# First pass over edges: rows of 128, edge numbers copied across partitions by DMA, and four wide products a step

## The edit

The 0/1 matrix and its matmuls, the ring of banks and the 26 products of 512 columns are gone. SyncE now issues ten DMAs a step that read rows of the edge table in DRAM and write each row into many partitions: 2 into `ES2` (128 partitions x 2048 numbers, 1.0 MB), 4 into `EV4` (128 x 3072, 1.6 MB) and 4 into `ES4` (128 x 1024, 0.5 MB). ScalarE spreads the gathered node rows so that each scalar stands twice and each component of a vector four times, TensorE turns them in 16 transposes a step (8 before), and VectorE makes one product of 2048 and three of 3072 columns. All contractions run over 128 rows: 22 fp32 matmuls a step in place of 26. `T3` is one fp32 matmul a half in place of two in fp32r, and VectorE reads it from PSUM. The adds into the table lag two steps in place of one. The gathers and adds of GpSimd themselves are as before.

```diff
-    "e0": {"w1": (P, 4 * S), "w2": (96, 8 * S), "w4": (96, 8 * 96),
-           "wm_s": (HALF, 2 * P), "wm_v": (HALF, 2 * 97), "wu": (HALF, 2 * D), "sum": (P, V),
-           "w3": (P, 2 * P), "gather": (P, 26 * P)},
+    "e0": {"w1": (P, 4 * S), "w2": (P, 2 * S), "w4": (P, 2 * V), "wm_s": (HALF, 2 * P), "wm_v": (HALF, 2 * 97),
+           "wu": (HALF, 2 * D), "sum": (P, V), "w3": (P, 2 * P)},
...
+        ES2, ES4, EV4 = two("es2", [P, 4, GR]), two("es4", [P, 2, GR]), two("ev4", [P, 2, 3, GR])
+        VE, VX = sbuf(nc, ctx, "e0_ve", [P, 2, 3, GR]), sbuf(nc, ctx, "e0_vx", [P, 2, 3, GR])
+        XX, XS, XV = two("xx", [P, T, 4 * P]), two("xs", [P, GR]), two("xv", [P, 3, GR])
...
-        ring = banks(nc, ctx, "e0_ring", 4)
+        T3 = ctx.enter_context(nc.psum_tensor("e0_t3", [P, 2, 512], F32))
         AS, AV = banks(nc, ctx, "e0_acc", 2)
+        out = banks(nc, ctx, "e0_out", 2)
...
-        sources = []
...
-        pr = Plan(core, ctx, name, [1] * len(sources), ring, 7, 4)
...
-                        if at.within(1, n):
-                            sc.add(pool, at.back(1), t)
-                walk(pool, n, body, lag=1, ahead=2)
+                        if at.within(2, n):
+                            sc.add(pool, at.back(2), t)
+                walk(pool, n, body, lag=2, ahead=2)
...
+                def copied(at):
+
+                    cols = bass.ds(at.g * GR, GR)
+                    if at.has(2):
+                        sp.wait_ge(contracted.sem, contracted.at(at.back(2), 2))
+                    for j in range(2):
+                        x = d["ea32"][0:8, cols].rearrange("(c j) e -> j c e", j=2)[j:j + 1, :, :]
+                        sp.dma_start(ES2[at.b][j::2, :, :], x.broadcast_to([S, 4, GR])).then_inc(es2_in.of(at), 16)
+                    if at.has(2):
+                        sp.wait_ge(contracted.sem, contracted.at(at.back(2), 6))
+                    for j in range(4):
+                        x = d["ea32"][8:32, cols].rearrange("(j k) e -> j k e", j=4)[j:j + 1, :, :]
+                        sp.dma_start(EV4[at.b][j::4, :, :, :].rearrange("p c i e -> p (c i) e"),
+                                     x.broadcast_to([V, 6, GR])).then_inc(ev4_in.of(at), 16)
+                    if at.has(2):
+                        sp.wait_ge(made.sem, made.at(at.back(2)))
+                    for j in range(4):
+                        x = d["ea32"][0:8, cols].rearrange("(c j) e -> j c e", j=4)[j:j + 1, :, :]
+                        sp.dma_start(ES4[at.b][j::4, :, :], x.broadcast_to([V, 2, GR])).then_inc(es4_in.of(at), 16)
...
+                def spread_out(at):
+
                     act.wait_ge(ga.here.of(at), ga.here.at(at))
-                    act.activation(XX[at.b][:, :, 0:P].rearrange("p t (r a) -> p t r a", r=2),
-                                   ga.rows[at.b][:, :, 0:S].unsqueeze(2).broadcast_to([P, T, 2, S]), ACT.Copy
+                    if at.has(2):
+                        act.wait_ge(turned.sem, turned.at(at.back(2)))
+                    x = ga.rows[at.b]
+                    act.activation(XX[at.b][:, :, 0:P].rearrange("p t (a j) -> p t a j", j=2),
+                                   x[:, :, 0:S].unsqueeze(3).broadcast_to([P, T, S, 2]), ACT.Copy
                                    ).then_inc(spread.sem, 1)
...
+                    for i in range(3):
+                        v = x[:, :, S:D].rearrange("p t (a i) -> p t i a", i=3)[:, :, i, :]
+                        act.activation(XX[at.b][:, :, (1 + i) * P:(2 + i) * P].rearrange("p t (a j) -> p t a j", j=4),
+                                       v.unsqueeze(3).broadcast_to([P, T, V, 4]), ACT.Copy).then_inc(spread.sem, 1)
+
+                def turned_out(at, k):
+                    if k == 0 and at.has(2):
+                        act.wait_ge(made.sem, made.at(at.back(2)))
+                        act.wait_ge(t3_done.sem, t3_done.at(at.back(2)))
+                    act.wait_ge(turned.sem, turned.at(at, k + 1))
+                    o = XS[at.b][:, :] if k == 0 else XV[at.b][:, k - 1, :]
+                    act.activation(o, front[k % 2][:, :], ACT.Copy).then_inc(x_ready.sem, 1)
...
+                def scalars(at):
+
+                    dve.wait_ge(es2_in.of(at), es2_in.at(at))
+                    dve.wait_ge(x_ready.sem, x_ready.at(at, 1))
+                    apart(core, dve, at)
+                    o = ES2[at.b][:, :, :]
+                    dve.tensor_tensor(o, o, XS[at.b][:, :].unsqueeze(1).broadcast_to([P, 4, GR]), ALU.mult
+                                      ).then_inc(made.sem, 1)
+
+                def vectors_of_edge(at):
+
+                    dve.wait_ge(ev4_in.of(at), ev4_in.at(at))
+                    if at.has(1):
+                        dve.wait_ge(contracted.sem, contracted.at(at.back(1), 4))
+                    dve.wait_ge(t3_done.sem, t3_done.at(at))
+                    apart(core, dve, at)
+                    dve.tensor_tensor(VE[:, :, :, :], EV4[at.b][:, :, :, :],
+                                      T3[:, :, :].unsqueeze(2).broadcast_to([P, 2, 3, GR]), ALU.mult
+                                      ).then_inc(made.sem, 1)
+
+                def dots(at):
+
+                    dve.wait_ge(made.sem, made.at(at, 2))
                     dve.wait_ge(x_ready.sem, x_ready.at(at))
...
+                    apart(core, dve, at)
+                    o = EV4[at.b][:, :, :, :]
+                    dve.tensor_tensor(o, o, XV[at.b][:, :, :].unsqueeze(1).broadcast_to([P, 2, 3, GR]), ALU.mult
+                                      ).then_inc(made.sem, 1)
+
+                def vectors_of_node(at):
+
+                    dve.wait_ge(es4_in.of(at), es4_in.at(at))
+                    if at.has(1):
+                        dve.wait_ge(contracted.sem, contracted.at(at.back(1), 8))
+                    apart(core, dve, at)
+                    dve.tensor_tensor(VX[:, :, :, :], XV[at.b][:, :, :].unsqueeze(1).broadcast_to([P, 2, 3, GR]),
+                                      ES4[at.b][:, :, :].unsqueeze(2).broadcast_to([P, 2, 3, GR]), ALU.mult
+                                      ).then_inc(made.sem, 1)
+
+                def body(at):
+                    scalars(at)
+                    if at.has(1):
+                        sc.index_of(dve, at.back(1))
+                    vectors_of_edge(at)
+                    sc.dve(dve, at)
+                    dots(at)
+                    sc.place(dve, at)
+                    vectors_of_node(at)
+                    dve.wait_ge(z_here.of(at), z_here.at(at))
+                    apart(core, dve, at)
+                    dve.tensor_copy(core.z["dst"][:, bass.ds(at.g * T, T)], ZG[at.b][:, :]).then_inc(z_kept.sem, 1)
+                    if at.last(n):
+                        sc.index_of(dve, at)
...
-                            pe.matmul(pr.bank(s)[0:m, :], hi["gather"][:, sel * P:sel * P + m], EH[at.b][:, :],
-                                      start=True, stop=True).then_inc(pr.filled.sem, 1)
...
+                        if at.has(1):
+                            pe.wait_ge(made.sem, made.at(at.back(1), 2))
+                        pe.matmul(T3[:, q, :], w["w3"][:, q * P:(q + 1) * P], XS[at.b][:, :], start=True, stop=True
+                                  ).then_inc(t3_done.sem, 1)
...
+                def to_scalars(lhs, x, half, start):
+                    return pe.matmul(AS[64 * half:64 * half + 64, :], lhs, x, start=start, stop=True,
+                                     skip_group_check=True)
+
+                def to_vectors(lhs, x, start):
+                    for i in range(3):
+                        ins = pe.matmul(AV[32 * i:32 * i + 32, :], lhs, x[:, i, :], start=start, stop=True,
+                                        skip_group_check=True)
+                    return ins
+
+                def sum_scalars(at, h):
+                    pe.wait_ge(made.sem, made.at(at, 1))
+                    if h == 0 and at.has(1):
+                        pe.wait_ge(sums.sem, sums.at(at.back(1), 1))
+                    for c in (2 * h, 2 * h + 1):
+                        ins = to_scalars(w["w1"][:, c * S:(c + 1) * S], ES2[at.b][:, c, :], c % 2, c < 2)
+                    ins.then_inc(contracted.sem, 1)
+
+                def sum_vectors_of_edge(at, q):
+                    pe.wait_ge(made.sem, made.at(at, 2))
+                    if q == 0 and at.has(1):
+                        pe.wait_ge(sums.sem, sums.at(at.back(1)))
+                    to_vectors(w["sum"], VE[:, q, :, :], q == 0).then_inc(contracted.sem, 1)
+
+                def sum_dots(at, c):
+                    pe.wait_ge(made.sem, made.at(at, 3))
+                    for k in ((0, 1), (2, 3, 4, 5))[c]:
+                        ins = to_scalars(w["w2"][:, k // 3 * S:(k // 3 + 1) * S], EV4[at.b][:, k // 3, k % 3, :],
+                                         k % 2, False)
+                    ins.then_inc(contracted.sem, 1)
+
+                def sum_vectors_of_node(at, c):
```

(190 more changed lines are left out.)

51 lines of the change are left out of this document (7 added, 44 removed).

## What the kernel has to compute

```python
xs, xv = _split(x[col], 64, 32); es, ev = _split(e, 8, 8)
s1 = jnp.einsum('ea,eb,abc->ec', xs, es, W1) * (1.0 / np.sqrt(64 * 8))
s2 = jnp.einsum('eai,ebi,abc->ec', xv, ev, W2) * (1.0 / (np.sqrt(3.0) * np.sqrt(32 * 8)))
out_s = (s1 + s2) * inv_sqrt2
v1 = jnp.einsum('ea,ebi,abc->eci', xs, ev, W3) * (1.0 / np.sqrt(64 * 8))
v2 = jnp.einsum('eai,eb,abc->eci', xv, es, W4) * (1.0 / np.sqrt(32 * 8))
out_v = (v1 + v2) * inv_sqrt2
messages = jnp.concatenate([out_s, out_v.reshape(out_v.shape[0], -1)], axis=-1) @ Wm + bm
agg = jax.ops.segment_sum(messages, row, num_segments=50000)
upd = jnp.concatenate([x, agg], axis=-1) @ Wu + bu
```

## The kernel as it stood

| | before |
|---|---|
| median of 3 runs | 7559.72 us (7558.16 to 7561.35) |
| profiled execution | 7569.5 us, span 7567.9 us |
| busy share of the span | TensorE 91%, VectorE 78%, ScalarE 40%, GpSimd 42% |
| TensorE granted clock, mean of the span | 0.943 of full speed |
| steps of `edges0`, from the first turned rows to the last matmuls | about 437 to 1812 us, 49 steps, 28.0 us each |
| steps of `edges3` | about 4520 to 7530 us, 49 steps, 61.4 us each |

### One profiled run, no edit

One profiled execution on the slowest core, in us unless ns is written; L12 is line 12 of the kernel. 1 busy time (PEld: TensorE's weight loads), 2 busy tenths in 40 slices (PEclk: granted clock), 3 DMA queues, 4 the chain that ended last, 5 costly groups with the idle time before them and its releaser, 6 DMA issues. The chain is left out here.

```text
span 7567.9 us, 126424 instructions
## 1 busy us (share of the span) xinstructions
PE 6882.8 (91%) x34308; PEld 3821.4 (50%) x34308; DVE 5918.3 (78%) x11628; ACT 3057.2 (40%) x7256; POOL 3192.3 (42%) x2650
## 2 busy tenths in 40 slices
PE   8889999997878699988886979999999999999998
PEld 7844444443555588875664963333333333333332
DVE  6767777775666599983333859999999999999997
ACT  6732222222887577765453852222222222222221
POOL 6235555553777444337775012333333333333331
PEclk9999999998998888888887989999999999999999
DMA  8932222221444444444443878888888888888886
GB/s 294 345 94 39 38 36 38 38 39 32 70 68 70 93 160 160 160 141 70 67 68 77 298 252 282 278 275 279 279 271 275 278 278 271 276 279 276 276 279 204
DMA packets 687561, 1344.42 MB, mean 178 GB/s; under 512 B 171709, under 2 KB 288509, under 8 KB 687097
## 3 DMA queue, kind: packets, MB, share of 16 engines
q1 hardware_dynamic: 485560, 1067.57, 40.8%
q0 software_dynamic: 180320, 177.17, 14.0%
q10 hardware_dynamic: 21600, 98.75, 3.6%
HBM read 1037.24 MB, written 305.84 MB: 177 GB/s over the span
## 5 line engine op out<-in xcount | busy, mean ns | idle before, releaser
L1904 PE MATMUL e_acc<-e_rs,e_w 128*64 128x512 f32 x3136 | 926.8, 603 | 5.0 <-DVE e_rs L1812 5.0
L1812 DVE TENSOR_TENSOR e_rs<-e_rs,e_a 128x2048 f32<-128x2048 f32 x392 | 893.6, 2280 | 18.8 <-DMA e_rs<-e_spill_s 18.8
L475 POOL DMA_INDIRECT e_b<-table_H,e3d_gi x196 | 356.4, 1818 | 1104.4 <-PE e_front L1844 1059.3
L956 PE MATMUL e_acc<-e_f,e_w 96*96 96x512 f32 (+3 forms) x2548 | 796.9, 606 | 0.0
L1904 PE MATMUL e_acc<-e_rv,e_w 128*64 128x512 f32 x2352 | 781.0, 597 | 0.0
L1806 DVE TENSOR_TENSOR e_ft<-e_tb,e_a 128x1536 f32<-128x1536 f32 x392 | 685.9, 1750 | 96.9 <-PE e_tb L1889 96.9
L1913 PE MATMUL e_acc<-e_ft,e_w 128*32 128x512 f32 x4704 | 751.6, 598 | 0.0
L584 POOL DMA_INDIRECT out_x<-e_so,e_si x196 | 339.2, 1731 | 962.4 <-ACT e_so L572 726.3
L1818 DVE TENSOR_TENSOR e_rv<-e_rv,e_a 128x1536 f32<-128x1536 f32 x392 | 685.4, 1749 | 0.5 <-DMA e_rv<-e_spill_v 0.5
L1806 DVE TENSOR_TENSOR e_ft<-e_tb,e_xv 128x1536 f32<-128x1536 f32 x392 | 684.0, 1745 | 0.0
L885 DVE TENSOR_TENSOR e_f<-e_ring,e_xv 96x512 f32<-96x512 f32 x784 | 499.3, 681 | 92.3 <-PE e_ring L948 85.5
(11 more groups left out here) (203 smaller groups left out, 15117.3 us busy)
## 6 DMA issues: line engine op xcount, KB each, us to landing
e_rs<-e_spill_s SPq DMA_DIRECT2D x784, 512.0 KB, 6.5
e_rv<-e_spill_v SPq DMA_DIRECT2D x1568, 192.0 KB, 5.9
table_H<-n_h ACTq DMA_DIRECT2D x98, 640.0 KB
e_xv<-e_spill_v SPq DMA_DIRECT2D x196, 192.0 KB
table_AGG<-n_zero ACTq DMA_DIRECT2D x49, 648.0 KB
n_a<-table_AGG SPq DMA_DIRECT2D x98, 324.0 KB, 4.2
n_x<-in_X SPq DMA_DIRECT2D x49, 640.0 KB
table_X<-n_y SPq DMA_DIRECT2D x49, 640.0 KB
```

The lines of the kernel that those rows point to most:

```text
L475: pool.indirect_dma_start(self.rows[at.b][:, t, 0:self.width], None, self.core.d[self.table], bass.IndirectOffsetOnAxis(ap=self.index[at.b ...
L956: pe.matmul(acc[r0:r0 + lhs.shape[1], :], lhs, pr.tile(m)[0:r, :], start=start, stop=True, skip_group_check=True).then_inc(pr.contracted.s ...
L1812: dve.tensor_tensor(RS[c % 4][:, :, :], RS[c % 4][:, :, :], A0[at.b][:, :].unsqueeze(1).broadcast_to([P, 4, GR]), ALU.mult).then_inc(ss_ma ...
L1904: ins = pe.matmul(AS[S * half:S * (half + 1), :], lhs, rhs, start=j < 2, stop=True, skip_group_check=True)
```

## Expected

GpSimd's indirect DMAs were to bound the first edge pass: 17.9 us a step, with about 3 us of add delay and some slower gathers 21 us, against 28.0. 48 steps x 7.0 us = 336 us less: 7225 us, between 7060 and 7450.

## Measured

The kernel now needs 4.7% more time.

The changed kernel takes 7918.72 us (median of 4 runs, 7917.75 to 7923.43) where the kernel before takes 7560.53 us: 4.7% slower, ratio 1.0472 with a 95% interval of 1.0454 to 1.0490. The difference is 358 us.

A forecast was written before the change was run, and what follows sets the result against it.

The forecast's parts named there:

- The work of VectorE: First edge pass: 12.3 us for the four products and some 3 us for the targets, 15.5 us a step against about 21.
- that of TensorE: First edge pass: contractions run side by side in halves or thirds of its columns, under 16 us for all that is left.
- GpSimd's issues as the new floor: First edge pass: GpSimd keeps its 12 indirect DMAs; four adds 4.48 us apart make 17.9 us a step.
- The copies by DMA delay an add about once a step: First edge pass: 3.1 MB more copies a step make adds wait for landings, about one delay of 3 us a step.
- The strongest way to the other side: All four adds wait, at 4.48 + 3.9 us: GpSimd 33 us a step, kernel about 7,800 us; chance of slower overall 0.06.
- Some slower gathers: First edge pass: slower gathers, given no size of their own, included with the add delay in the expected 21 us a step.

## Review

### Why the prediction was wrong

The prediction was 7225 us, faster by 336 us; the kernel became slower by 358 us. The main cause is a loop of waits between VectorE and GpSimd that the new order of VectorE's work, with adds that lag two steps, closes. VectorE now copies Z's values at the very end of a step (which lets GpSimd start its next four gathers of Z and, behind the first of them, four adds) and prepares the scatter indices early in the next step, for which it must wait until just those adds have landed. So GpSimd's 23.6 us and VectorE's 13.1 us follow each other in place of running side by side: 36.7 us a step in the middle of the pass, against 28.0 us. VectorE's part holds no wait for TensorE. With the index copy moved back beside the copy of Z's values, and nothing else changed, the kernel took 7519.63 us in place of 7918.72; with the copy of Z's values moved to the index copy instead, 7568.19 us. In the kernel before the two copies stood next to each other in VectorE's order, so the loop held GpSimd's part alone and had room under 28 us: the index copy did not wait for adds, and GpSimd stood idle for some 10 us of each step.

**The work of VectorE: right; that of TensorE: a little too low.** The products were said to take 2.28 and three times 3.35 us, and took that. VectorE is busy 324 of 800 us in the pass, 14.7 us a step, where 15.5 us were predicted. TensorE was put under 16 us; it is busy 17.7 us a step at a granted clock of 0.73, and 17.4 us at 0.92 in the shortest steps measured. That did not decide the time, since TensorE is idle half of it.

**GpSimd's issues as the new floor, 4 x 4.48 = 17.9 us a step: right as a floor of GpSimd alone, wrong as the length of a step.** This is the step that failed. The prediction took the largest load of any engine and added some waits; it never followed which wait of VectorE is released by GpSimd and which of GpSimd by VectorE. All that it needed was in the program: the index copy waits for the adds of three steps back, GpSimd issues those adds behind a gather of Z, and that gather waits for the copy of Z's values at the end of VectorE's step before.

**The copies by DMA delay an add about once a step, by 3 us: right.** One add in four waits for a landing, 3.1 us on average. With the copies cut to a fiftieth the changed kernel took 7820.41 us, 98 us less (2.3 us a step by the lengths of the steps), and was still 243 us slower than the kernel before, so they cannot explain the loss.

**The strongest way to the other side was named wrongly.** It was that each add waits 3.9 us, 33 us a step, 7,800 us. The time came near that by luck, through another mechanism: three of four adds do not wait at all. (The 3.9 us were also the whole idle time ahead of an add, of which 0.30 us stand ahead of every issue.)

**"Some slower gathers": too small, and for another reason.** A VectorE product whose inputs both lie in SBUF holds back an indirect DMA whose issue on GpSimd begins under it: each of the 66 such issues in 600 us of the changed kernel with the index copy moved back ended 0.8 to 1.5 us after the product, about its own usual length. In the changed kernel this matters little, since GpSimd works mostly while VectorE waits. It is what the loop hid: with the index copy back beside the copy of Z's values, adds take 2.37 us to issue in place of 1.62 and a step takes 26.6 us. With one operand of the three products that read SBUF alone taken from PSUM instead, the issues are short again and the kernel takes 7337.46 us. So even with the loop opened the change as written gains under 1% of the time, and in neither order tried did a step come near the predicted 21 us. In this pass of the kernel before the products of 512 columns had a PSUM bank as one input, and its adds took 1.63 us. But its last pass has products with both inputs in SBUF, and the gathers of node rows for `e_b` there took 1.82 us on average beside 0.996 us in the first pass: the prediction took the undisturbed issues for its floor and did not ask what made the others longer.

What was not tried: the adds lagging one step again in place of two. By the program the loop needs the lag as well, since with a lag of one the index copy would wait for adds issued a step earlier; but such adds would wait for rows mixed in the same step, and what that would cost is open.

### What to carry to other kernels

Where a change shortens every engine's work, draw the loop before summing: from each wait that one engine releases for another, follow the program order on both until it comes back, and add what stands in it in series; a step is never shorter than the longest such round, however small the loads. A four-column copy that releases another engine belongs right behind the wait that depends on that engine, or ahead of the long work, never at the far end of it. And where GpSimd's indirect DMAs are near the bound, look at the operands of VectorE's long operations: one input in PSUM left GpSimd's issues at their usual 0.95 to 1.63 us, two in SBUF made them up to 4.65 us.

### What the hardware showed that was not expected

An issue of an indirect DMA on GpSimd that began while VectorE multiplied two SBUF operands did not end before that product had (66 of 66 in 600 us); 18 adds already under way when the product began took their usual 1.62 us. With 2048 and 3072 columns, issues of 0.95, 0.99 and 1.62 us (a gather of Z, a gather of nodes, an add) became 2.80, 3.80 and 4.65 us; with one operand in PSUM they were 0.96, 0.99 and 1.63 us under products of the same length, and cutting the copies by DMA made no difference (2.37 and 2.39 us for an add). What the two engines share there, no run shows. The Trainium skill, page "SBUF — State Buffer", section "Who interferes with whom", says that `tensor_tensor` with both inputs in SBUF contends with GpSimd's reads, and that in a probe `tensor_tensor` was not seen to stall DMA; the reason it gives for that, that descriptor generation needs another interface than the one `tensor_tensor` takes, it marks as inferred. For indirect DMAs the trace here agrees with the first half and disagrees with the second: these issues are stalled, in fp32, until the product ends.

TensorE's granted clock in the pass was 1.00 before and 0.72 in the changed kernel, which leaves TensorE idle for some 19 us of each step; with 23.2 and 20.1 us a step it was 0.87 and 0.92. It was a consequence and not a cause: TensorE is not in the loop, for in the 13.1 us of VectorE's part the longest idle time is 0.2 us.
